# Mamba-2 mixer and ternary FFN layer on eight cores: one-instruction SiLU, re-ordered mixer units, and a re-staged hand-over from output projection to FFN

## The edit

- SiLU of the convolution, of B and C and of the gate is one ScalarE instruction; tanh and the VectorE multiplies go, and the halving of the convolution weights with them. A one-column SiLU (`junk`) stands between the two evacuations of a unit's projection on ScalarE.
- The second pass has another order on TensorE: half of the next unit's projection, state products, the other half, sum of squares, next gate, y, next transposes. The state products share the y banks; the sum of squares is summed in a bank of its own. The bf16 copy of the state goes from ScalarE to VectorE, and relu and exp of the decay are apart.
- Output projection: the first four units of four token tiles are computed ahead of the last unit's y; eight weight places in all; the last column block keeps eight units resident and finishes tile by tile in a staggered order. Each result is added in one VectorE instruction to the residual, which is loaded into the place of the sum.
- Hand-over: two quantised tiles can be held, the transposes go by halves of eight into bf16 banks, and gate and up have five weight places at first.

The core of the diff:

```diff
...
-    xqT = AR3[:, 0:NKC * T]
-    xtb = [cv(AR5, 24576 + i * 2048, 512, F32) for i in range(2)]
+    xqT = [AR3[:, jg * 8192:(jg + 1) * 8192].rearrange("p (k t2) -> p k t2", k=NKC) for jg in range(2)]
-    xqbf = cv(AR6, 8192, HID, BF16)
+    xqb = [cv(AR6, 8192, HID, BF16), cv(AR5, 24576, HID, BF16)]
     wgb = [AR5[:, i * 4096: i * 4096 + 2048] for i in range(3)]
     wub = [AR5[:, i * 4096 + 2048: (i + 1) * 4096] for i in range(3)]
+    wgb += [XT[:, i * 4096: i * 4096 + 2048] for i in (6, 7)]
+    wub += [XT[:, i * 4096 + 2048: (i + 1) * 4096] for i in (6, 7)]
+    GB, UB = (0, 1, 6, 2), (4, 5, 7, 3)
...
+    def wop_of(n):
+        if n // 4 % 2 == 0:
+            return wring[n % 4]
+        return cv(AR2, n % 4 * 8192 + 4096, 2048, BF16) if n < 8 else AR3[:, 8192 + n % 4 * 2048: 8192 + n % 4 * 2048 + 2048]
...
     def pe_ds(t, oc):
...
         for c in range(NTT - 1):
-            bank, k = (7, c) if c < 4 else (6, c - 4)
-            mm = t.matmul(pb[bank][:, k * 128:(k + 1) * 128], BT[:, c * 128:(c + 1) * 128],
-                          Xw[oc % 2][:, c * 128:(c + 1) * 128],
-                          start=(c == 0 or c == 4 and oc == 0), stop=(c in (3, 6)))
+            if c in (0, 4) and oc > 0:
+                t.wait_ge(ygr.h, ygr.at((oc - 1, c // 4)))
+            elif c in (0, 4):
+                t.wait_ge(tv.h, tv.at(("g0", c // 4)))
+            mm = t.matmul(pb[4 + c // 4][:, c % 4 * 128: c % 4 * 128 + 128], BT[:, c * 128:(c + 1) * 128],
+                          Xw[oc % 2][:, c * 128:(c + 1) * 128], start=(c in (0, 4)), stop=(c in (3, 6)))
         mm.then_inc(dsf.h, dsf.up(oc))
...
-        for oc in range(NOC):
-            pe_gate(t, oc)
-            if oc == 0:
-                pe_s0(t, NOC - 1)
-            else:
-                pe_y(t, oc - 1)
-            pe_xt(t, NOC + oc)
-            if oc + 1 < NOC:
-                pe_hs(t, NOC + oc + 1)
+        pe_gate(t, 0)
+        pe_s0(t, NOC - 1)
+        pe_xt(t, NOC)
+        for oc in range(NOC - 1):
+            pe_hs(t, NOC + oc + 1, 0)
+            pe_ds(t, oc)
+            pe_hs(t, NOC + oc + 1, 1)
             if oc > 0:
                 pe_ss(t, oc - 1)
-            pe_ds(t, oc)
+            pe_gate(t, oc + 1)
+            pe_y(t, oc)
+            pe_xt(t, NOC + oc + 1)
+        pe_outproj_head(t, 0)
+        pe_ds(t, NOC - 1)
+        pe_outproj_head(t, 1)
+        pe_ss(t, NOC - 2)
+        pe_outproj_head(t, 2)
+        pe_outproj_head(t, 3)
         pe_y(t, NOC - 1)
-        t.wait_ge(rec.h, rec.at((NOC - 1, 6, 1)))
-        t.wait_ge(acd.h, acd.at(NOC - 2))
         pe_ss(t, NOC - 1)
         pe_outproj(t)
         pe_ffn(t)
...
+    def pe_outproj_head(t, n):
+        for tt in range(4):
+            pe_op_unit(t, n, tt)
+    def pe_op_quad(t, tt, n0):
+        for n in range(n0, n0 + 4):
+            pe_op_unit(t, n, tt)
     def pe_outproj(t):
-        for n in range(28):
+        for n in range(4):
+            for tt in range(4, NTT):
+                pe_op_unit(t, n, tt)
+        for n in range(4, 24):
             for tt in range(NTT):
                 pe_op_unit(t, n, tt)
-        for n in range(28, 32):
-            t.wait_ge(wr_ld[n % 4].h, wr_ld[n % 4].at(3 * NOC + n))
-        for tt in range(NTT):
-            for n in range(28, 32):
-                pe_op_unit(t, n, tt)
-            if tt == 4:
-                pe_xq(t, 0)
-            elif tt == 6:
-                pe_xq(t, 1)
+        for tt in range(4):
+            pe_op_quad(t, tt, 24)
+        pe_op_quad(t, 0, 28)
+        pe_op_quad(t, 4, 24)
+        pe_op_quad(t, 1, 28)
+        pe_op_quad(t, 5, 24)
+        pe_op_quad(t, 2, 28)
+        pe_xq(t, 0)
+        pe_op_quad(t, 6, 24)
+        pe_op_quad(t, 3, 28)
+        pe_xq(t, 1)
+        pe_op_quad(t, 7, 24)
+        pe_op_quad(t, 4, 28)
         pe_xq(t, 2)
+        pe_op_quad(t, 5, 28)
+        pe_op_quad(t, 6, 28)
         pe_xq(t, 3)
+        pe_op_quad(t, 7, 28)
     def pe_gate_up(t, m):
+        gb, ub = pb[GB[pair_of(m)]], pb[UB[pair_of(m)]]
...
     def pe_ffn(t):
-        pe_gate_up(t, 0)
-        pe_xq(t, 4)
-        pe_gate_up(t, 1)
-        pe_xq(t, 5)
-        pe_xq(t, 6)
-        pe_gate_up(t, 2)
-        pe_xq(t, 7)
-        for m in range(3, 128):
+        for m in range(4):
+            pe_gate_up(t, m)
+            pe_xq(t, 4 + m)
+        for m in range(4, 128):
             pe_gate_up(t, m)
...
     def dve_rec(v, oc):
...
+        v.wait_ge(rec.h, rec.at((oc, 6, 1)))
+        if oc > 0:
+            v.wait_ge(yf.h, yf.at((oc - 1, 1)))
+        v.tensor_copy(Sbf[:], S32[:]).then_inc(sbf.h, sbf.up(oc))
...
-            v.scalar_tensor_tensor(yg[:, b], pb[4 + half][:, :], 0.5, g_v[:, b],
-                                   ALU.mult, ALU.mult).then_inc(ygr.h, ygr.up((oc, half)))
+            v.tensor_mul(yg[:, b], pb[4 + half][:, :], g_v[oc % 2][:, b]).then_inc(ygr.h, ygr.up((oc, half)))
...
-    def dve_gate(v, oc):
-            v.scalar_tensor_tensor(g_v[:, b], thg[:, b], 1.0, pb[2 + half][:, :],
-                                   ALU.add, ALU.mult).then_inc(g_rd.h, g_rd.up((oc, half)))
...
     def dve(v):
...
         for oc in range(NOC):
-            if oc > 0:
-                dve_rec(v, oc - 1)
-            if oc > 1:
-                dve_acc(v, oc - 2)
-            dve_hs(v, NOC + oc)
-            dve_hs_silu(v, NOC + oc)
+            dve_xw(v, NOC + oc)
             if oc > 0:
                 dve_y(v, oc - 1)
-            else:
-                dve_s0(v, NOC - 1)
-            dve_xw(v, NOC + oc)
-            dve_gate(v, oc)
             dve_mix(v, oc)
-        dve_rec(v, NOC - 1)
-        dve_acc(v, NOC - 2)
+            dve_rec(v, oc)
+            if oc + 1 < NOC:
+                dve_hs(v, NOC + oc + 1)
         dve_y(v, NOC - 1)
-        dve_acc(v, NOC - 1)
         dve_outproj(v)
         dve_ffn(v)
     def dve_res(v, jg, tt):
-        k = jg * NTT + tt
+        blk = r_of(tt)[:, jg * 512:(jg + 1) * 512]
+        v.wait_ge(opf.h, opf.at((jg, tt)))
+        v.wait_ge(rs_a.h, rs_a.at("rstd"))
+        v.wait_ge(xt_ld[jg // 2][tt].h, xt_ld[jg // 2][tt].at(0))
+        v.scalar_tensor_tensor(blk, pb[tt][:, :], rstd8[:, tt:tt + 1], blk, ALU.mult,
+                               ALU.add).then_inc(ope.h, ope.up((jg, tt)))
+    def dve_stat(v, jg, tt):
...
+        if tt > 0:
+            dve_q1(v, tt - 1)
...
+        if tt > 0:
+            dve_q2(v, tt - 1)
...
     def dve_outproj(v):
         for jg in range(3):
             for tt in range(NTT):
                 dve_res(v, jg, tt)
+            for tt in range(NTT):
+                dve_stat(v, jg, tt)
         for tt in range(NTT):
-            dve_res(v, 3, tt)
+            if tt < 7:
+                dve_res(v, 3, tt)
+            if tt == 6:
+                dve_res(v, 3, 7)
+            dve_stat(v, 3, tt)
             dve_ln(v, tt)
-            if tt > 0:
-                dve_quant(v, tt - 1)
-        dve_quant(v, NTT - 1)
+            if tt == 6:
+                dve_p(v, 0)
+        dve_q1(v, NTT - 1)
+        dve_q2(v, NTT - 1)
...
+    def act_hs_silu(s, q):
+        s.wait_ge(tap.h, tap.at((q, 2)))
+        if q >= 2:
+            s.wait_ge(trf.h, trf.at(q - 2))
+        if q >= NOC + 2:
+            s.wait_ge(yf.h, yf.at((q - NOC - 2, 1)))
+        s.activation(hs_v[q % 2][:], u_v[q % 2][:], AF.Silu).then_inc(hs_rd.h, hs_rd.up(q))
...
+    def act_exp(s, oc, j):
+        m = 2 * oc + j
         s.wait_ge(rlu.h, rlu.at(m))
         if oc > 0:
             s.wait_ge(yf.h, yf.at((oc - 1, 1)))
         s.activation(E_v[j][:], abc[m % 3][:], AF.Exp, scale=-1.0).then_inc(ex.h, ex.up((oc, j)))
-    def act_state(s, oc):
-        s.wait_ge(rec.h, rec.at((oc, 6, 1)))
-        if oc > 0:
-            s.wait_ge(yf.h, yf.at((oc - 1, 1)))
-        s.copy(Sbf[:], S32[:]).then_inc(sbf.h, sbf.up(oc))
     def act_gate(s, oc):
         for half in range(2):
...
-                s.wait_ge(g_rd.h, g_rd.at((oc - 1, half)))
-            s.activation(thg[:, half * 512:(half + 1) * 512], pb[2 + half][:, :], AF.Tanh,
-                         scale=0.5).then_inc(tg.h, tg.up((oc, half)))
+            if oc > 1:
+                s.wait_ge(ygr.h, ygr.at((oc - 2, half)))
+            s.activation(g_v[oc % 2][:, half * 512:(half + 1) * 512], pb[2 + half][:, :],
+                         AF.Silu).then_inc(g_rd.h, g_rd.up((oc, half)))
...
     def act(s):
...
         for oc in range(NOC):
-            if oc > 0:
-                act_state(s, oc - 1)
-            act_hs_tanh(s, NOC + oc)
-            act_gate(s, oc)
-            act_decay(s, oc, 0)
+            act_exp(s, oc, 0)
+            act_exp(s, oc, 1)
             if oc > 0:
                 act_square(s, oc - 1)
-            act_decay(s, oc, 1)
             if oc + 1 < NOC:
-                act_hs(s, NOC + oc + 1)
-        act_state(s, NOC - 1)
+                act_hs(s, NOC + oc + 1, 0)
+                s.activation(junk[:], eps5[:], AF.Silu)
+                act_hs(s, NOC + oc + 1, 1)
```

(176 more changed lines are left out.)

220 lines of the change are left out of this document (86 added, 134 removed).

## What the kernel has to compute

```python
def mixer(x):                       # 2048 wide, 64 heads of 64, state 128
    gate, hbc, dt = split(x @ in_proj_w.T)
    hs, B, C = split(silu(causal_conv4(hbc) + conv_b))
    dt = softplus(dt + dt_bias); A = -exp(A_log)
    # per token: state = state * exp(dt * A) + (dt * hs) B^T ; y = state C
    y = (y + D * hs) * silu(gate)                      # 4096 wide
    y = y * rsqrt(mean(y * y) + 1e-5) * norm_weight
    return y @ out_proj_w.T
x  = layernorm(x + mixer(x))
xq = activation_quant(rms_norm(x))                     # 8-bit levels, scaled back
p  = silu(xq @ sign(W_g).T) * (xq @ sign(W_u).T)       # 8192 wide
x  = layernorm(x + p @ sign(W_d).T)
```

## The kernel as it stood

| | before |
|---|---|
| median of 3 runs | 2585.44 us |
| profiled execution, time | 2587.35 us |
| profiled execution, span of its slowest core | 2585.8 us |
| TensorE busy (matmul) | 2414.8 us, 93% |
| VectorE busy | 994.8 us, 38% |
| ScalarE busy | 1046.4 us, 40% |
| mean granted clock of TensorE, slowest core | 0.981 |

### Its profile

The page is one execution under the profiler, slowest core; times in us unless marked ns, Lnnn a source line. Parts: engine busy times, 40 slices in busy tenths (PEclk is TensorE's granted clock), DMA queues, the critical chain, the costliest instruction groups (busy, mean ns, idle before and its releaser), DMA issues.

```text
span 2585.8 us, 35992 instructions; the slowest of 8 cores (2571.1 to 2585.8 us)
## 1 busy us (share of the span) xinstructions
PE 2414.8 (93%) x13120; PEld 1136.0 (44%) x13120; DVE 994.8 (38%) x1660; ACT 1046.4 (40%) x1480; POOL 211.8 (8%) x433
## 2 busy tenths in 40 slices
PE   3898998899999979997799999999999999999998
PEld 1454444444444434443344444444444444444443
DVE  1767767888888871435310010010110100101003
ACT  1344446767676761014433333333333334222320
POOL 1000010011001000000000000000000010000000
PEclk9999998999999989998999999999999999999999
DMA  9633466677767654765434434434434437637556
GB/s 156 101 54 63 76 110 148 135 159 139 155 135 157 138 124 72 139 116 143 101 73 82 79 69 81 80 69 81 82 68 79 82 68 130 144 66 151 99 110 244
DMA packets 96285, 281.65 MB, mean 109 GB/s; under 512 B 11120, under 2 KB 19568, under 8 KB 94064
## 3 DMA queue, kind: packets, MB, share of 16 engines
q0 software_dynamic: 51024, 177.56, 40.0%
q1 hardware_dynamic: 45088, 101.79, 14.5%
HBM read 431.28 MB, written 25.56 MB: 177 GB/s over the span
## 4 chain that ended last, share of the span: by engine, by line
PE 76%; DVE 13%; issue 4%; ACT 4%; DMA 2%; DVEq 0%; POOL 0%; ACTq 0%; SPq 0%; POOLq 0%
PE pb L603 17%; PE pb L574 17%; PE pb L576 17%; PE pb L271 14%; PE pb L516 8%; DVE AR L619 6%; DVE AR L768 2%; DVE AR L625 2%; ACT AR L995 2%; DMA XT<-x_prev 1%; PE pb L393 1%; PE pb L314 1%; DMA s_dram<-AR 1%; PE pb L416 0%; ACT AR L983 0%
## 5 line engine op out<-in xcount | busy, mean ns | idle before, releaser
L574 PE MATMUL pb<-AR 128*128 128x512 bf16 x2048 | 778.0, 380 | 1.8 <-ACT AR L1129 1.8
L576 PE MATMUL pb<-AR 128*128 128x512 bf16 x2048 | 777.9, 380 | 0.0
L271 PE MATMUL pb<-AR 128*128 128x512 bf16 x2048 | 460.4, 384 | 0.0
L1179 ACT ACTIVATE AR<-pb 128x512 bf16<-128x512 f32 x128 | 76.3, 597 | 575.7 <-PE pb L576 575.7
L574 PEld LDWEIGHTS pb<-AR 128*128 128x128 bf16 x2048 | 200.8, 98 | 244.8 <-issue 4.3
L576 PEld LDWEIGHTS pb<-AR 128*128 128x128 bf16 x2048 | 200.7, 98 | 242.3 <-issue 1.9
L271 PEld LDWEIGHTS pb<-AR 128*128 128x128 bf16 x2048 | 199.9, 99 | 232.4 <-issue 10.2
L619 DVE SCALAR_TENSOR_TENSOR AR<-AR,convw_sb 128x1024 f32<-128x1024 bf16 x192 | 246.7, 1285 | 70.5 <-ACT AR L983 53.8
L516 PE MATMUL pb<-AR,XT 128*128 128x512 bf16 x1024 | 226.5, 385 | 5.9 <-DMA AR<-wop 5.9
L271 PE MATMUL pb<-XT,AR 128*128 128x512 bf16 x1024 | 228.8, 382 | 0.0
L603 PE MATMUL pb<-AR,XT 128*128 128x512 bf16 x1024 | 223.5, 381 | 3.7 <-ACT AR L1171 3.7
(11 more groups left out here) (157 smaller groups left out, 1986.8 us busy)
## 6 DMA issues: line engine op xcount, KB each, us to landing
AR<-whs POOLq DMA_DIRECT2D x64, 512.0 KB, 8.4
AR<-ab_dram SPq DMA_DIRECT2D x64, 512.0 KB, 8.0
AR<-wg POOLq DMA_DIRECT2D x64, 512.0 KB, 5.7
AR<-wu POOLq DMA_DIRECT2D x64, 512.0 KB, 7.6
AR<-wd POOLq DMA_DIRECT2D x64, 512.0 KB, 11.4
AR<-wgt POOLq DMA_DIRECT2D x32, 512.0 KB, 6.3
AR<-ea_dram SPq DMA_DIRECT2D x64, 256.0 KB, 6.0
AR<-wop POOLq DMA_DIRECT2D x32, 512.0 KB, 5.3
```

The source lines that it names most:

```text
L271: mm = t.matmul(pb[bank][:, :], w[:, kc * 128:(kc + 1) * 128], x[:, kc * T + half * 512: kc * T + (half + 1) * 512], start=(kc == 0), stop ...
L574: t.matmul(pb[m % 4][:, :], wg3[:, kc, :], xqTr[:, kc, jg * 512:(jg + 1) * 512], start=(kc == 0), stop=(kc == NKC - 1))
L576: mm = t.matmul(pb[4 + m % 4][:, :], wu3[:, kc, :], xqTr[:, kc, jg * 512:(jg + 1) * 512], start=(kc == 0), stop=(kc == NKC - 1))
L1179: s.activation(sgev[m % 4][:], pb[m % 4][:, :], AF.Silu).then_inc(slu.h, slu.up(m))
```

## On the chip

The edit saved 4.0% of the run time.

The changed kernel took 0.9595 of the time before (95% interval 0.9573 to 0.9616): 2480.8 to 2481.1 us against 2584.8 to 2587.0 us. The gain is about 105 us; 83 had been forecast.

What follows compares the result with a forecast made beforehand. TensorE was taken to set the pace in the mixer's second pass, output projection and hand-over, so only its idle time and lost clock could return: 35, 6, 12, 24 and 6 us, together 83, giving 2502 us, range 2468 to 2545.

Steps and rivals of the forecast that it cites:

- TensorE waits 1.6 us a unit for the multiply: Mixer's second pass: transposes wait for VectorE's half of SiLU, 51 us over 32 units; clearing all but 0.4 us gives 35 us.
- The clock recovers: Mixer's end and around the LayerNorm: granted clock of 0.80 and 0.88 should partly recover, 6 us off.
- The first pass gives 6 us: Mixer's first pass: the 1225 ns multiply taken off its VectorE chain gives perhaps 6 us, an estimate.
- The end of the mixer: TensorE idles 14.8 us at clock 0.80; out-projection work on four token tiles covers that, 12 us off.
- The hand-over: Around the LayerNorm, 7.2 + 24.6 us idle: eight units kept for the last columns let VectorE start earlier, 24 us off.
- Switching ScalarE between SiLU and exp: Second pass, two alternations a unit: function switches eat ScalarE's 5 us slack, mixer gains almost nothing, 2530 us; three in ten.
- The forecast's estimate of 17.4 us a unit: Second pass: ScalarE's need per unit if each switch between sets costs 2.66 us; total then near 2522 us.

## Looking back

### Why the prediction was right, and where it fell short

The forecast was 2502 us and faster; about 2481 us came out, in the forecast range of 2468 to 2545 us. The main cause of the outcome: in the second pass of the mixer TensorE no longer waits for the chain from the state products over recurrence, taps and SiLU to the next unit's transposes, a wait of 1.6 us in each unit before. A unit fell from 18.65 to 17.06 us, 48 of 107 us in 30 units. Two edits do this. SiLU as one instruction takes the multiply's 1.22 us off the chain's end. The state products placed between the two halves of the projection end 3 us sooner, and the recurrence starts 1 us sooner, as VectorE has other work until then. With only one of the two in place TensorE waits again, less than 1 us a unit: with the state products late the kernel took 2498 to 2500 us (17.59 us a unit), with tanh and multiply 2517 to 2519 us (17.78 us), with both 2599 to 2603 us (20.48 us).

Step by step:

- *TensorE waits 1.6 us a unit for the multiply, and the change should clear it but for 0.4 us: 35 us.* This held, mechanism and size. The ordinary units fell from 18.27 to 17.06 us, 1.21 us each, 36 us over 30. In place of 0.4 us the state products wait 0.21 us a unit for the y banks, 6.4 us in all. The step on how it comes about was partly wrong: the forecast had the change put gate and y products between the taps and the transposes, but they stood there before as well. What moved was the state products. With them put back alone the kernel took 18 us more.
- *The clock recovers: 6 us.* At the two places that it was meant for, the mixer's end and the hand-over, this was somewhat low: from the 31st y to the first down product 45.4 us went, and idle time fell by 36.1 of them. The other 9.3 us can be put down to the clock, an estimate: its granted value there was 0.65 and 0.86 before and 0.93 to 1.00 after. What the forecast left out is the clock in the units. In the kernel before, five of 30 units took 20.1 to 22.1 us, with 8.3 to 9.0 us for a projection that takes 7.07 otherwise; these five hold the other 11 of the 48 us. A stretch of 100 us without such a unit (550 to 650 us) had clock 1.00, the first unit, behind a wait of 4.3 us for the first state copy, 0.78. Six matmuls that nobody reads, put into the 1.5 to 1.8 us wait of the kernel before, made it 17 to 21 us faster, 15.6 of it in the 30 units. From this the clock's share of the gain in the units can be put at 11 to 16 us, an estimate, as in the changed kernel wait and low clock are gone together. Why four units were hit and the others, with the same wait, were not, no run here shows. The Trainium skill, "TensorE: Matmul & The Clock Gate", section "What's actually happening", has the array at half rate after idling and at full rate when busy. The trace agrees on the levels: in such a unit, behind a wait of 1.8 us, the projection's matmuls of 512 columns started 0.43 us apart at first (1.2 GHz) and then 0.22 us apart (2.4 GHz).
- *The first pass gives 6 us.* Up to the first y of the second pass 14 us went, and with the multiply put back all 14 came back. The mechanism held, and the size was low by 8 us.
- *The end of the mixer: 12 us.* Idle time there fell from 14.8 to 2.6 us: 12.2 us. The output projection's matmuls now start at 890.4 us, ahead of the last y at 905.2; before, they started at 971.6 us, behind it. No run takes this out alone.
- *The hand-over: 24 us, as eight resident units let VectorE start earlier.* Idle time fell by 23.9 us, but for another reason in the main, so the size was luck in part. With four units in place of eight, and without the staggered order, the kernel took 2490 to 2493 us and waited 9.4 us more. The other 14.5 us belong to what else was changed there (residual added in one instruction, two quantised tiles held, halves in place of quarters, more weight places); which of these, no run here tells apart.
- *Switching ScalarE between SiLU and exp could eat the gain, three chances in ten.* It didn't. Each switch shows as a table load of 1.28 us, two a unit. ScalarE is busy 87.3 of 100 us for 71.5 before, 14.9 us of a 17.06 us unit, and before the SiLU that matters it still waits 0.9 us for the taps: the loads stand in time that it has. The Trainium skill, "ScalarE: Activation LUTs", section "What ACT_TABLE_LOAD costs", adds a drain to the load's 1283 ns, 2.66 us in all; the load agrees with the trace to the nanosecond, the drain doesn't show: the next instruction starts 0.01 us behind the load, and the load 0.02 us behind the one ahead of it. The measurement decides. The forecast's estimate of 17.4 us a unit by that price doesn't follow from its own terms: 13 us and two switches of 2.66 us are 18.3.

Taken together, the units were under-sized by 13 us, nearly all of it the clock's, and the stretch ahead of the first y by 8. The forecast idle times at the mixer's end and at the hand-over held to the microsecond, the second partly by a wrong reason.

### What to carry to other kernels

Where one wait ends every unit of a loop, lay out the chain that ends it and TensorE's own work side by side: the unit is about the longer of the two, edits that shorten the chain overlap, and beyond TensorE's own work they give nothing more. Work that feeds another engine sooner helps only as far as that engine is free: 3 us sooner on TensorE were 1 us on VectorE here. A wait of a microsecond or two in each unit can cost more than its length, if the work behind it runs at the lower clock and starts the next chain later; look for units of two lengths in the timeline. If such a wait can't be removed, filling it with matmuls that nobody reads is a cheap test, and here it paid by itself.

### What the runs showed of the hardware

- The clock's cost set in suddenly. With 0.9 us of wait in each unit (the state products alone put back), and with 0.7 and 0.2 us (tanh and multiply alone put back), the granted clock from 450 to 850 us stayed 1.00. In the kernel before, with 1.5 to 1.8 us, it was 0.99, with single units two microseconds longer. With both edits put back and 2.2 us of wait it was 0.91, and every unit was 1.7 us longer than with the wait filled (20.48 for 18.73 us). So two edits that cost 18 and 37 us apart cost 120 us together.
- Adding 186 matmuls of 512 columns to the kernel with both edits put back made it 54 us faster.
- A table load between SiLU and exp took 1283 ns, 47 times out of 47 in 400 us, and no further pause.
